# One straight program instead of five passes, with a batch's first twelve scores among the last down products of the batch in front

### What is the reference?

```python
h = tok_ref(x, W)                          # windows, real FFT, projection to 64 features
h = concatenate([h, txt], axis=1)          # 1024 + 32 tokens
# attention 1 ("x side"): one head of 64, relative bias, no mask
a = layernorm(layernorm(h), g1, b1)
q, k, v = split(a @ qkv_w + qkv_b)
att = softmax(q @ k.T + rel_bias) * scale
h = h + layernorm((att @ v) @ proj_w + proj_b, g2, b2)
# attention 2 ("y side"): 4 heads of 16 (2 of keys), rotary, causal
u = layernorm(h); n = rmsnorm(u)
att = softmax(causal(rope(q) @ rope(k).T / 4))
u1 = u + (att @ v) @ wo.T
# mixture of 8 experts, the best 2 of them weighted, hidden 170
f = rmsnorm(u1); w = top2(softmax(f @ router.T))
for e in range(8): out += w[:, e] * ((silu(f @ w1[e].T) * (f @ w3[e].T)) @ w2[e].T)
h = h + u1 + out
```

### What was edited?

The five passes become one block. Every step now carries its batch, semaphores count on over all batches instead of being cleared, the loop is unrolled, and the barriers between the passes are gone. Where two batches share banks, explicit waits stand in for the barrier (`after_up`, `after_down`, `s_qm`, `s_w2c`). The first twelve S2 scores of the next batch, HEAD, are placed at steps 36 to 43 of the experts' list (steps 33 to 43 are the last eleven groups of three down products); before batch 0 they are spread among the last six steps of the fill. The input load of a batch is issued when the token stage in front has let go of its buffer, no longer at the start of a pass.

```diff
-ORDER_FIRST = [[("fold", 0)]] + TOK_X + place(TOK_HEAD + TOK_TAIL, (WEIGHTS, WEIGHTS_AT))
-ORDER_START = A1 + place(X_END + HEADS, (TOK_X + TOK_HEAD + TOK_TAIL, START_AT))
-ORDER_FULL = A12_TOK + place(MOE + MOE_END, (X_END + HEADS, X_AT), (TOK_HEAD + TOK_TAIL, NEXT_AT))
-ORDER_LAST1 = A12_END + place(MOE + MOE_END, (X_END + HEADS, X_AT))
-ORDER_END = A2 + Y_MID + MOE + MOE_END
+def of_pass(b, steps):
+    return [[(e[0], 0 if e[0] in SETUP else b + SHIFT.get(e[0], 0)) + e[1:] for e in s] for s in steps]
...
+HEAD = A2[:NH * len(a2_s(A2_TILES[0]))]
+HEAD_AT = [36, 36, 37, 37, 38, 39, 39, 40, 41, 41, 42, 43]
...
+def moe(b, *sides):
+    main = of_pass(b, MOE + MOE_END)
+    sides = [(of_pass(b, steps), places) for steps, places in sides]
+    return place(main, *sides, (of_pass(b + 1, HEAD), HEAD_AT))
...
+ORDER = of_pass(-2, [[("fold", 0)]] + TOK_X + place(TOK_HEAD + TOK_TAIL, (WEIGHTS, WEIGHTS_AT)))
+TOK_ALL = of_pass(-1, TOK_X + TOK_HEAD + TOK_TAIL)
+ORDER += of_pass(-1, A1) + place(of_pass(-1, X_END + HEADS), (TOK_ALL, START_AT))
+ORDER = ORDER[:-6] + spread(ORDER[-6:], of_pass(0, HEAD))
+for _b in range(B - 2):
+    ORDER += of_pass(_b, A12_TOK[len(HEAD):]) + moe(_b, (X_END + HEADS, X_AT), (TOK_HEAD + TOK_TAIL, NEXT_AT))
+ORDER += of_pass(B - 2, A12_END[len(HEAD):]) + moe(B - 2, (X_END + HEADS, X_AT))
+ORDER += of_pass(B - 1, A2[len(HEAD):] + Y_MID + MOE + MOE_END)
...
+                def tok(b, g):
+                    if g == 2 and b + 1 < B:
+                        taken(sp, "tok", b, 2)
+                        load_x(sp, b + 1, s_xload)
...
+                def score_bank(*s):
+                    g = plan.score[s]
+                    if g >= 2:
+                        pe.wait_ge(s_red, g - 1)
+                    if plan.after_up[s]:
+                        pe.wait_ge(s_u, plan.after_up[s])
+                    return bank[g % 2]
...
-            nums = [s.num for s in sems]
-            nc.gpsimd.sem_clear(range(min(nums), max(nums) + 1))
-            nc.all_engine_barrier()
-        run_pass(Plan(ORDER_FIRST), None, 0)
-        run_pass(Plan(ORDER_START), None, 1)
-        with nc.Fori(0, B - 2) as b:
-            run_pass(Plan(ORDER_FULL), b, b + 2)
-        run_pass(Plan(ORDER_LAST1), B - 2, None)
-        run_pass(Plan(ORDER_END), B - 1, None)
+        plan = Plan(ORDER)
+        with nc.Block() as block:
...
+        nums = [s.num for s in sems]
+        nc.gpsimd.sem_clear(range(min(nums), max(nums) + 1))
+        nc.all_engine_barrier()
```

More of the change, by code:

```diff
@@ L208 @@
 A12_TOK = A12[:LAST_A2] + place(A12[LAST_A2:], (Y_MID, MID_AT), (TOK_X, TOK_AT))
-ORDER_FIRST = [[("fold", 0)]] + TOK_X + place(TOK_HEAD + TOK_TAIL, (WEIGHTS, WEIGHTS_AT))
-ORDER_START = A1 + place(X_END + HEADS, (TOK_X + TOK_HEAD + TOK_TAIL, START_AT))
-ORDER_FULL = A12_TOK + place(MOE + MOE_END, (X_END + HEADS, X_AT), (TOK_HEAD + TOK_TAIL, NEXT_AT))
-ORDER_LAST1 = A12_END + place(MOE + MOE_END, (X_END + HEADS, X_AT))
-ORDER_END = A2 + Y_MID + MOE + MOE_END
+SETUP = {"fold", "wa", "wt", "w2blocks", "rel", "relq", "w2"}
+SHIFT = {e[0]: n for n, steps in ((2, TOK_X + TOK_HEAD + TOK_TAIL), (1, A1 + X_END + HEADS)) for s in steps for e in s}
+def of_pass(b, steps):
+    return [[(e[0], 0 if e[0] in SETUP else b + SHIFT.get(e[0], 0)) + e[1:] for e in s] for s in steps]
+HEAD = A2[:NH * len(a2_s(A2_TILES[0]))]
+assert HEAD == A12[:len(HEAD)] and all(s[0][0] == "S2" for s in HEAD)
+HEAD_AT = [36, 36, 37, 37, 38, 39, 39, 40, 41, 41, 42, 43]
[11 more added lines that the diff above has]
+ORDER += of_pass(B - 1, A2[len(HEAD):] + Y_MID + MOE + MOE_END)
 class Plan:
@@ L223, in __init__ @@
     def __init__(self, order):
-        order = sum(order, [])
-        self.order, self.names = order, {s[0] for s in order}
+        self.order = order = sum(order, [])
         self.first = {}
         self.score, self.exp, self.job, self.used, self.output = {}, {}, {}, {}, {}
-        ns = nk = nv = 0
+        self.scores, self.exps = {}, {}
+        self.after_up, self.after_down = {}, {}
+        ns = nk = nv = nu = nd = 0
+        up_in, down_in = [0] * 6, [0] * 6
         for at, s in enumerate(order):
-            kind, i = s[0], s[1]
-            self.first.setdefault(kind, at)
+            kind, b, i = s[0], s[1], s[2]
+            self.first.setdefault((kind, b), at)
+            self.scores.setdefault((kind, b), ns)
+            self.exps.setdefault((kind, b), nk)
             if kind in ("S1", "S2"):
                 self.score[s] = ns
+                self.after_up[s], up_in[ns % 2] = up_in[ns % 2], 0
                 ns += 1
@@ L236, in __init__ @@
                 self.exp[s] = nk
+                self.after_up[s], up_in[2 + nk % 2] = up_in[2 + nk % 2], 0
                 assert nk < PT_RING or nk - PT_RING in self.used, "the ring of exponentials is too short"
@@ L240, in __init__ @@
                 nv += 1
-                for e in [("E1", i, s[2])] if kind == "V1" else [("E2", i, h, s[2]) for h in range(NH)]:
+                for e in [("E1", b, i, s[3])] if kind == "V1" else [("E2", b, i, h, s[3]) for h in range(NH)]:
                     self.used[self.exp[e]] = nv
-                self.output[kind, i] = nv
+                self.output[kind, b, i] = nv
+                k = 5 if kind == "V1" else 4
+                self.after_down[s], down_in[k] = down_in[k], 0
+            if kind == "up":
+                nu += 1
+                for k in range(2):
+                    up_in[2 * pair(i * NC + s[3]) + k] = nu
+            if kind == "down" and (i + 1) % NC == 0:
+                down_in[4 + (2 * CHUNK_TILES + i // NC) % 2] = NT * b + 2 * CHUNK_TILES + i // NC + 1
             if kind in self.JOBS:
-                self.job[kind, i] = len(self.job)
+                self.job[kind, b, i] = len(self.job)
             if kind in self.TURNS:
                 for p in range(2):
[L248 to L253, removed]
+                    self.job[kind, b, p] = len(self.job)
     def count(self, step, among):
-        return 1 + sum(self.before(a, step) for a in among if a != step)
+        return sum(k in among and at <= self.first[step] for (k, _), at in self.first.items())
 CENTER, NORM_X, GAIN_X, SPLIT_X, SPLIT_Y = ("ln1a", "ln2a", "ln3a"), ("ln1b", "ln2b", "ln3b"), ("ln1c", "ln3c"), ("ln1c", "aosplit1"), ("ystart", "aosplit2", "rmsb")
@@ L401, in program @@
         s_sc, s_red, s_st, s_exp, s_used = (sem(n) for n in ("s_sc", "s_red", "s_st", "s_exp", "s_used"))
-        s_masks = sem("s_masks")
+        s_masks, s_w2c, s_qm = sem("s_masks"), sem("s_w2c"), sem("s_qm")
         s_relb, s_relt, s_relq = (sem(n) for n in ("s_relb", "s_relt", "s_relq"))
@@ L407, in program @@
             "s_logit", "s_gexp", "s_ab", "s_silu", "s_u", "s_w2", "s_res"))
[L410 removed]
+        s_out = sem("s_out")
         def chunk_cols(t):
             return t * CW, min((t + 1) * CW, TOK)
[L415 to L513, removed]
[L514 to L1443 removed]
```

1582 lines of the change are left out of this document (835 added, 747 removed).

### What did one profiled run look like?

One profiled execution on the slowest core, in us unless ns is written; L12 is line 12 of the kernel. 1 busy time (PEld: TensorE's weight loads), 2 busy tenths in 40 slices (PEclk: granted clock), 3 DMA queues, 4 the chain that ended last, 5 costly groups with the idle time before them and its releaser, 6 DMA issues. The chain is left out here.

```text
span 892.3 us, 17730 instructions
## 1 busy us (share of the span) xinstructions
PE 700.5 (79%) x7005; PEld 507.5 (57%) x7021; DVE 520.9 (58%) x1244; ACT 346.8 (39%) x798; POOL 138.0 (15%) x251
## 2 busy tenths in 40 slices
PE   6648984478999788678999788687998787875596
PEld 6335862335776567535776567535777476453276
DVE  0553434565544588665544588675544897753566
ACT  0233322535533435325533435335543451454331
POOL 4120015100102232000102132000112230001100
PEclk9956977569998879969999879969998998798799
DMA  9405000050000000050000000000000000000000
GB/s 171 88 0 97 1 1 1 1 97 1 3 2 1 1 1 2 13 99 1 2 2 1 1 0 2 13 1 1 3 1 2 1 1 13 1 2 1 1 1 13
DMA packets 23853, 14.41 MB, mean 16 GB/s; under 512 B 14426, under 2 KB 23642, under 8 KB 23770
## 3 DMA queue, kind: packets, MB, share of 16 engines
q1 hardware_dynamic: 16426, 10.86, 6.7%
q10 hardware_dynamic: 7344, 2.39, 1.7%
HBM read 12.16 MB, written 1.09 MB: 15 GB/s over the span
## 5 line engine op out<-in xcount | busy, mean ns | idle before, releaser
L1250 DVE TENSOR_REDUCE pmax<-bank 128x1 f32<-128x512 f32 (+14 forms) x288 | 152.1, 537 | 123.4 <-PE bank L648 57.4
L895 ACT ACTIVATE pt<-bank 128x512 f32<-128x512 f32 (+4 forms) x328 | 141.3, 462 | 107.4 <-PE bank L621 33.2
L720 PE MATMUL bank<-ht_m,wt_hi 128*128 128x384 bf16 (+3 forms) x264 | 90.5, 349 | 31.5 <-DVE hid L1410 31.1
L738 PE MATMUL bank<-w2s,hid 128*128 128x128 f32 (+4 forms) x792 | 106.5, 280 | 0.4 <-DVE hid L1410 0.4
L738 PEld LDWEIGHTS bank<-w2s,hid 128*128 128x128 f32 (+2 forms) x792 | 102.2, 191 | 5.9 <-DVE hid L1410 0.9
L645 PE MATMUL bank<-fk,fq 128*32 128x352 bf16 (+6 forms) x232 | 86.5, 378 | 22.4 <-PEq L1443 10.4
L927 ACT ACTIVATE silu<-bank 128x384 f32<-128x384 f32 (+2 forms) x132 | 59.5, 463 | 101.1 <-PE bank L721 100.0
L631 PE MATMUL bank<-v,pt 128*128 128x65 f32 (+3 forms) x648 | 87.6, 278 | 5.8 <-ACT pt L895 5.7
L721 PE MATMUL bank<-ht_m,wt_lo 128*128 128x384 bf16 (+3 forms) x264 | 89.8, 347 | 0.0
L631 PEld LDWEIGHTS bank<-v,pt 128*128 128x128 f32 (+3 forms) x648 | 77.4, 185 | 15.3 <-issue 5.0
L666 PE MATMUL bank<-fqm,fk 128*128 128x128 bf16 (+1 forms) x720 | 69.4, 213 | 21.0 <-ACT pt L895 19.0
(11 more groups left out here) (225 smaller groups left out, 1248.4 us busy)
## 6 DMA issues: line engine op xcount, KB each, us to landing
xs<-in_x SPq DMA_DIRECT2D x8, 1024.0 KB, 10.9
hid<-in_w ACTq DMA_DIRECT2D x4, 320.0 KB
out_dram<-res SPq DMA_DIRECT2D x4, 192.0 KB, 2.3
pt<-bias_ext SPq DMA_DIRECT2D x1, 576.0 KB, 7.1
pt<-in_w ACTq DMA_DIRECT2D x1, 340.0 KB, 12.8
hid<-in_tok_w SPq DMA_DIRECT2D x1, 288.0 KB
out_dram<-res SPq DMA_DIRECT2D x4, 64.0 KB, 1.7
const<-in_const ACTq DMA_DIRECT2D x1, 212.5 KB, 2.6
```

Of the source, the lines that this page charges most:

```text
L720: nc.tensor.matmul(dst, wt(wt_hi, first + c, r), ht_m[:, a:z], start=True, stop=False)
L738: last = nc.tensor.matmul(dst[0:w, C * e0:C * (e0 + ne)], hid[0:r, t % 2, c, q0:q0 + w], w2s[0:r, C * blk:C * (blk + ne)], start=(c == 0), ...
L895: nc.scalar.activation(pt[0:kw, g % PT_RING, 0:m * w], bank[2 + g % 2][0:kw, 0:m * w], ACT.Exp, scale=scale_).then_inc(s_exp, 1)
L1250: nc.vector.tensor_reduce(parts[:, n:n + 1], bank[g % 2][0:w, 0:cols[1] - cols[0]], AX.X, ALU.max).then_inc(s_red, 1)
```

### What were the times without the change?

| what | value |
|---|---|
| median of 3 executions | 895.12 us (893.87 to 895.28) |
| the profiled execution, its own time | 894.03 us |
| its span | 892.3 us |
| TensorE matmul busy | 700.5 us (79%) |
| TensorE weight load busy | 507.5 us (57%) |
| VectorE busy | 520.9 us (58%) |
| ScalarE busy | 346.8 us (39%) |
| GpSimd busy | 138.0 us (15%) |
| mean granted TensorE clock | 0.868 of full speed |

### Did it help?

Change in run time: -1.8%.

The changed kernel takes 879.01 us (median of four executions, 877.89 to 879.8) against 894.5 us (892.33 to 895.28) for the kernel before on the same occasions: a ratio of 0.9824, 95% interval 0.9807 to 0.984, or 15.5 us less. The forecast was 868 us with a range of 858 to 880 us.

What follows compares the result with a forecast made beforehand. VectorE was taken to set the pace at the seams, so its idle time was counted: about 10, 6, 4.5, 8 and 1 us, stated sum about 29, less 2 for the input load, giving 868 us, range 858 to 880.

Steps and rivals of the forecast that it cites:

- the gaps: At the three seams behind experts, VectorE's idle time before the twelve score reductions: 6.94 us (loop's turn), 3.08 and 2.55 us.
- VectorE sets the pace of a seam, so its idle time can be counted: At the four seams before a second attention neither engine is full; VectorE's idle time counts, about 10 us at the loop's turn.
- the two extras: At each seam behind experts: VectorE's 1.49 us wait for the next tile's scores, plus down-product waits filled by scores, estimated 1.5 us.
- The loop's turn is dearer by 4 us: Seam from batch 0 to 1: costs 4 us more than the other two seams behind experts; unrolling takes that away.
- Batch 0: about 8 us: End of the fill: 9.9 us can move into holes, less about 2 us that reductions delay split and stack steps.
- Batch 2 to 3: about 4.5 us: Last seam behind experts: its 2.55 us gap with the same two extras gives about 4.5 us.
- The seam behind the first pass: about 1 us: Seam between the first pass and what follows: adds about 1 us to the gain.
- 2 us off for the earlier input load: Second batch's input, loaded earlier, meets the weight loads: 2 us taken off the gain.
- The strongest other case, near 900 us: Reductions delay down products and stack steps 6.5 us at four seams; unrolled instruction fetch returns the gaps; slower: chance 0.04.

### Why the forecast had the direction right and the size too large

A seam is here the stretch from a batch's sixth expert result to the row maximum of the second tile of the next batch's second attention (in front of batch 0: from the fill's last copy into `fk`). A stack step is a group of TensorE transposes of the next first attention's queries and keys, copied out by ScalarE. "The straight program" is the changed kernel with the twelve scores left behind the last down product, where they stood before.

**The main cause of the measured outcome** is the removal of the barriers, together with the block ends and the loop's turn that went with them; no run takes these apart. The straight program took 879.8 us, 15.4 us below the kernel before and within 1 us of the whole change at 879.0 us. Seam by seam it saves 1.6, 5.9, 2.7 and 2.4 us against the kernel before (30.07, 33.73, 30.50 and 26.08 us become 28.48, 27.79, 27.77 and 23.68).

**The early scores add nothing in sum.** On top of the straight program they win 3.4 us at the fill and 1.7 us at batch 2 to 3, and lose 2.9 us at each of the two seams that carry a token stage: a sum of -0.7 us. With the scores moved at the fill and at batch 2 to 3 alone the kernel took 873.1 us, 5.9 us below the changed one; the two losses are 5.7 us.

So the direction was right for one half of its reasons. That 879.0 us lies within the forecast's range, 1 us below its upper end, is due to the barriers alone: in the forecast's sum the gaps stood for about 15 us, which is near what they gave, and the early scores for most of the rest, which did not come.

Point by point:

- *VectorE sets the pace of a seam, so its idle time can be counted.* True of the kernel before, of the straight program, and of batch 2 to 3. **This is the step that failed**, at the two seams with a token stage: the forecast gave them about 10 and 6 us, counting gap, wait for the row maximum and waits for down products, and they gave 3.1 and -0.1 us. That is 13 us too much out of a forecast gain of 27. The gaps were nearly right: the straight program gave 5.9 and 2.7 us there where 6.9 and 3.1 us were counted. Wrong were the two extras, counted at +1.5 us each: the early scores gave -2.9 us at each of these seams and not +3. Once scores, down products and stack steps share one queue, VectorE waits for TensorE: 3.62, 1.45 and 2.85 us in one seam.
- *Why TensorE fell behind there.* Before, it ran the down products ahead of VectorE, 36 matmuls of them in one run of 4.29 us. Now a score waits until VectorE has emptied a score bank (0.43 and 1.15 us in front of two scores at batch 1 to 2), and every down product behind it in the queue waits too; the work so deferred then ran at half clock. At batch 1 to 2 of the changed kernel the granted clock was 0.50 from 560.7 to 574.4 us, and six down products took 1.65 us there against 0.88 to 0.94 us at 1.00. In the kernel before, the half clock fell from 578.8 to 595.9 us, where the kernel was already past its down products and VectorE was setting the pace of the twelve scores; that it cost less there is argued from this, and no run separates it. The Trainium skill, "TensorE: Matmul & The Clock Gate", Part 1, says that the throttled state is the default and that activity releases it; the two levels in this trace, 0.50 and 1.00, agree, and with 28 unused matmuls a seam added in TensorE's waits the clock stayed at 1.00 over both seams up to the first tile's row maximum. That shortened each of them by 1.6 us, from 30.6 to 29.1 us. The kernel as a whole took 878.8 us, as good as the 879.0 us without them: the profiled execution was 2.3 us longer between and behind the seams, and why stays open.
- *The order in the queue.* With each score ahead of the stack step at the same place, the seams took 29.4 and 29.1 us, 1.3 and 1.5 us less, and the kernel 876.7 us. Up to the first tile's row maximum they took 20.5 instead of 22.2 us, at a mean grant of 0.67 against 0.69, so that this gain is not the clock's; but some ten of the 106 matmuls had moved behind that maximum, and there part of the gain was lost again. The Trainium skill, "PSUM — Partial Sum Buffer", Engine vs sequencer instructions, says that matmuls start and complete in program order and that the queues of ScalarE and VectorE are strictly first in, first out. The trace agrees: at batch 1 to 2 of the changed kernel the score at 565.40 us runs only after a stack step that waited 1.00 us for ScalarE's copy. Unused matmuls and earlier scores together gave 28.3 and 28.6 us (and 878.0 us in all), about 2.2 us a seam less than the changed kernel, where the straight program has 27.8 us. So, by the length of the seams, clock and order explain most of the loss of 2.9 us, and some 0.5 to 0.8 us a seam stay unexplained; that these come from down products held behind the score banks is argued from the queue, not shown by a run.
- *The loop's turn is dearer by 4 us.* Right for the idle time: TensorE stood idle 8.43 us in front of the first score there, against 4.57 and 4.05 us at the next two seams. The whole seam was dearer by 3.2 us (33.73 against 30.50 us), and in the straight program both token seams take the same 27.8 us. The Trainium skill, "Runtime: NRT & Kernel Launch", Instruction fetch mechanics, says that a taken branch out of the fetched pages has to fetch its target first. That fits the extra 3.9 us; no run here separates it from the barrier.
- *Batch 0: about 8 us.* It gave 4.95 us, 1.6 of it from the barrier. The stack steps were held back by 2.5 us, near the 2 us of the forecast; missing in the sum was that the twelfth score stands behind the last stack step, which leaves 1.4 us of it uncovered.
- *Batch 2 to 3: about 4.5 us.* It gave 4.05 us, 2.4 of it from the barrier. That the two numbers are near is partly luck: the forecast added a gap of 2.55 us and the same two extras of 1.5 us, which makes 5.6 us and not 4.5, and the early scores gave 1.7 us of the 3 us counted. (With 5.6 us the forecast's terms add up to about 30.5 us; as written, to 29.5.) *The seam behind the first pass: about 1 us.* It gave 0.9 us.
- *2 us off for the earlier input load.* It cost at most 0.2 us: the set-up ran 0.8 us late already in its first VectorE step on the attention weights (`wa_hi`), before that load was issued at 36.5 us, and never more than 1.0 us late behind it. In the straight program, with the same load, it was late by 0.3 us.
- *The strongest other case, near 900 us*, had the reductions hold back down products and stack steps. Holding back is real and did the damage at two seams, at 2.9 us each and not at 6.5 us at four. Its other half, that instruction fetch of the unrolled program gives the gaps back, did not come: the straight program is unrolled too and took 15.4 us less than the kernel before.

### What carries over to other kernels?

A gap that ends at a barrier and a piece of work that could fill it are two changes; time them apart, as the second one here cost at two of four places 5.7 us, a little more than the 5.0 us that it gained at the other two. Work issued early into an engine's in-order queue also brings its waits with it: before placing it, ask which work behind it in the queue will now wait for the other engine, and whether that work had been running ahead. Where TensorE's wait is spread over a stretch of heavy matmuls, look at the granted clock of that stretch as well as at its idle time.

### What did the runs show of the hardware that was not expected?

The half clock can be moved from one stretch to another by the order of the work alone. From the sixth result of batch 1 to the first row maximum of batch 2 the mean grant was 0.84 in the straight program, 0.69 with the twelve scores moved ahead in it and 1.00 with 28 unused matmuls a seam added to that. The same 106 matmuls had TensorE busy for 14.35 us in the straight program and 18.60 us with the scores moved (14.85 us at 0.81 in the kernel before). The straight program's window:

```profile
556.10:575.40 19.30, 14.35 (x106) 9.43 (x104) 15.54 (x30) 5.41 (x11) 0.07 (x1) 0.84 0.07 15
```

And a stretch that nobody had touched, the first attention behind the first S1 score, took 56.3 us in one profiled execution and 59.7 us in another (the straight program's), at mean grants of 0.89 and 0.84 and with the same 503 matmuls: over 3 us between two executions that no edit explains.
